# A decoder layer on one core: attention values on small tiles, gate transposes behind them, and new edges at start and end

## The chip, the cores and the metric

The kernel runs on one core of a Trainium2 chip. The metric is device time in microseconds for one execution; lower is better. TensorE multiplies, VectorE (DVE), ScalarE (ACT) and GpSimd (POOL) do the elementwise work, and each has its own in-order queue of instructions; SyncE (SP) issues the DMAs. The engines synchronise by semaphores that the code increments and waits for by hand.

## The reference, cut to what matters

`x` is 8 batches of 256 tokens of 128 features. Three layers follow, each on the normalised `x` and added back to it. The change touches the first and the edges of the third.

```python
# 1: latent attention, H=16 heads, L=64 latents, D=8
k = rope((xn @ W_k.T).reshape(B, T, H, D)); v = (xn @ W_v.T).reshape(B, T, H, D)
gates = softmax((xn @ W_g.T).reshape(B, T, H, L) * scale)       # over the latents
scores = einsum('zhld,bhncd->bhnlc', q, kc) * scale             # 2 chunks n of 128 tokens
scores = where(c <= l, scores, -inf)                            # so only 64 tokens a chunk count
attn = einsum('bhnlc,bhncd->bhld', softmax(scores), vc)         # summed over the 2 chunks
x = x + einsum('bhld,bthl->bthd', attn, gates).reshape(B, T, C) @ W_p.T
# 2: mLSTM mixing with ctx, 4 heads of 32, gates by exp of cumulated logs, RMS norm
# 3: MoE: 2 shared experts, 8 routed, top 2 with a capacity of 640
x = x + sum_e comb[:, e] * (silu(xn @ Wg[e]) * (xn @ Wu[e])) @ Wd[e] + shared(xn)
```

## The kernel before, in words

**Attention (steps 0 to 7, one a batch).** A step t works on batch t and, in the same queues, finishes batch t-1 and prepares t+1. A score tile has 128 rows (two heads of 64 latents) and 1024 columns: 8 head pairs `p`, each with 64 tokens of chunk 0 and 64 of chunk 1. It lies in PSUM `ps1` (two banks); the two gate tiles (128 tokens, 16 heads of 64) lie in `ps0` and `ps2`, smaller things in `ps3` and `ps4` (one bank each).

TensorE's order in `step` (L1234), written out by hand, is: `attn_scores` (mask L1257, scores L1260, in tiles of 64 rows), `gates(0)` (L1243, three split products for each half), `heads(t)` (L1201, the weighted latents of batch t-1, in tiles of 32 columns), `transpose_xn2` of t-2, `gates(1)`, `transpose_xn` of t+1, `transpose_heads`, `transpose_prob` (L1273), `keys_values` of t+1 (L1186 to L1188), `transpose_wn`, `values` (L1280), `project` (L1223), and the transposes of both gate tiles (L1267).

`values` takes the transposed probabilities of each pair as weights (128 tokens by 128 rows) and moves 34 columns of `vaug` over them: for each chunk the 16 value columns of the pair and a column of ones, which gives the softmax's sum, with zeros where the other chunk's tokens stand. fp32 matmuls are done in two records each, fp32 transposes in one.

VectorE's order (L791): statistics of t+2, largest value and subtraction of the scores (`subtract_max`, L765 and L766: s_max, s_sub), moments, the same for gate tile 0, `weights` (L779), the same for gate tile 1, `keys` (L774), then after `at_mm` the reciprocal of the sums (L815), the two normalised halves (L824) with `attn_residual` (L787) between them, statistics of t-1, the latents' sum (L836) and moments. The scores of the next step wait for `at_v`, the second normalised half, since they overwrite `ps1`.

ScalarE's order (L539): `copy_v`, `normalise` for t-2 and t+1 (with POOL's reciprocal root from `scale_bias`, L311), `copy_wu`, `copy_qT`, exponential of the scores (L517), `copy_xnT` (L482: key columns, the rounded copy, the full copy), `copy_pT` (L531), `copy_wnT`, the exponentials of both gate tiles (L480) and the copies of their transposes, `eT` (L537). POOL makes the low part of the split root (L326), the sum of the turned keys (L332), half of the latents (L338) and the two roots.

In the last step (t = 7) the gate rows of the mixing stage are woven in (`transpose_round`, `gates_of`, `log_parts`, `key_log_rows`).

**Mixing (t up to 8)** interleaves scores, decays, values and transposes (`mix_step`, L1411) with the first shared expert matmuls (`first_up`, `second_up`). Its first head matmuls, `heads(B)`, wait for both `eT` of step 7.

**Experts.** Four blocks of four token tiles, each over 8 experts: `up` (L1479), ScalarE's silu (L682), VectorE's product (L963), `down` (L1486), VectorE's weighting (L1046), POOL's sum (L426). The `down` results go to the two halves of `ps2` in turn. For the last block's experts 4 to 7 VectorE adds each weighted tile to `x` itself (`add_weighted`, L1076, L1081), after the sum of the first four (L1107), and the next `down` into the same half waits for it (`yw_v`). Two DMAs then store the last block.

**Start.** SP issues all loads in one row (L261 to L279): x of batch 0, identity, mask, key and value weights, gate matrix `wg`, the two rotations `turn`, the latents `qblk`, x of batch 1, the rest of x, and so on. POOL fills constants, then makes the first root. VectorE splits `wg` into a rounded high part (L747) and a low part (L751), both halves, before `keys(0)`. TensorE keeps itself warm with 16 matmuls on a constant.

## Time and profile before

| | |
|---|---|
| runs | 269.86, 271.71, 271.84 us (median 271.71) |
| profiled execution | 270.04 us, its span 267.9 us |
| granted TensorE clock | 0.998 |
| busy | TensorE 250.7, weight loads 204.8, VectorE 196.4, ScalarE 147.3, POOL 115.4 us |
| attention steps 0 to 7 | 10.9 to 112.7 us of the span |

The profile takes one execution apart: busy time by engine, the chain of work that ended last, groups of instructions by source line, and a timeline. Busy time of an engine that waits for nobody is what counts; an average over the span hides that the stages are bound by different engines. The end of a matmul is modelled, so starts are the safer number.

### The profile page before, as it was taken

How to read it: one execution, taken by the hardware profiler on the slowest of the kernel's cores; microseconds unless marked ns; L12 is line 12 of the kernel's file. 1: busy time of each engine (PE TensorE's matmuls, PEld its weight loads, DVE VectorE, ACT ScalarE, POOL GpSimd, SP SyncE). 2: the span in 40 equal slices, each digit the busy share in tenths (PEclk: the TensorE clock that was granted, in tenths of full speed). 3: DMA queues.
4: the chain of work that ended last, by engine and by line, in shares of the span. 5: the costliest groups of instructions: out<-in, count | busy, mean ns of one | idle time of the engine just before them, and what ended most of it. 6: DMA issues, size and time to landing. Idle time of an engine off the chain costs nothing.

```text
span 267.9 us, 6121 instructions
## 1 busy us (share of the span) xinstructions
PE 250.7 (94%) x2096; PEld 204.8 (76%) x2097; DVE 196.4 (73%) x494; ACT 147.3 (55%) x288; POOL 115.4 (43%) x208
## 2 busy tenths in 40 slices
PE   7789999999999999999999997899999999999993
PEld 2576879797878698766667775788888888889882
DVE  3797988989898878664568983857986475656566
ACT  3267787878887786647567787457221313132320
POOL 6412414144444443621459993950015636354530
PEclk9999999999999999999999999999999999999999
DMA  5998000000000000000000000000000010010101
GB/s 153 302 293 313 2 2 1 2 1 2 0 2 0 2 0 2 0 0 2 2 2 2 2 1 2 1 0 2 0 5 0 0 42 0 0 39 0 39 0 39
DMA packets 8088, 8.46 MB, mean 32 GB/s; under 512 B 1280, under 2 KB 6784, under 8 KB 7936
## 3 DMA queue, kind: packets, MB, share of 16 engines
q1 hardware_dynamic: 8064, 8.14, 9.5%
q8 instruction: 15, 0.25, 0.4%
q14 instruction: 9, 0.07, 0.1%
HBM read 7.09 MB, written 1.05 MB: 30 GB/s over the span
## 4 chain that ended last, share of the span: by engine, by line
PE 76%; DVE 8%; ACT 7%; issue 4%; POOL 4%; DVEq 0%; POOLq 0%; ACTq 0%
PE ps L1479 19%; PE ps L1486 12%; PE ps L1243 8%; PE ps L1280 5%; PE ps L1267 5%; PE ps L1375 4%; PE ps L1201 3%; PE ps L1260 3%; PE ps L1273 2%; ACT s_work L531 2%; PE ps L1354 2%; PE ps L1223 2%; PE ps L1209 1%; PE ps L1341 1%; ACT decay L602 1%
## 5 line engine op out<-in xcount | busy, mean ns | idle before, releaser
L682 ACT ACTIVATE g_sub<-ps 128x512 f32<-128x512 f32 x40 | 23.9, 596 | 56.3 <-PE ps L1479 55.5
L426 POOL TENSOR_TENSOR g_exp<-g_exp 128x512 f32<-128x512 f32 x24 | 30.9, 1288 | 47.9 <-DVE g_exp L1046 46.9
L493 ACT ACTIVATE xn<-x_res,nb,rs 128x128 f32<-128x128 f32 (+1 forms) x48 | 20.5, 485 | 13.7 <-POOL nb L320 13.5
L963 DVE TENSOR_TENSOR g_sub<-ps,g_sub 128x512 f32<-128x512 f32 x20 | 13.8, 688 | 12.5 <-ACT g_sub L682 12.5
L326 POOL TENSOR_TENSOR xn_lo<-xnT,xn_hi 128x256 fp32r<-128x256 f32 x8 | 6.3, 793 | 34.2 <-ACT xnT L487 34.2
L1486 PEld LDWEIGHTS ps<-we_d_s,g_sub 128*128 128x128 f32 x160 | 19.5, 192 | 1.9 <-DVE g_sub L963 1.1
L1486 PE MATMUL ps<-we_d_s,g_sub 128*128 128x128 f32 x160 | 20.0, 276 | 0.9 <-DVE g_sub L963 0.9
L766 DVE TENSOR_TENSOR g_sub<-ps,g_max 128x1024 f32<-128x1024 f32 x16 | 19.6, 1225 | 0.5
L537 ACT COPY eT<-ps 128x1024 f32<-128x1024 f32 x16 | 15.5, 1015 | 7.6 <-PE ps L1267 7.6
L602 ACT ACTIVATE decay<-ps,giT 128x384 f32<-128x384 f32 x32 | 16.8, 580 | 4.7 <-PE ps L1344 4.5
L765 DVE TENSOR_REDUCE g_max<-ps 128x16 f32<-128x1024 f32 x16 | 19.3, 1207 | 0.0
L402 POOL TENSOR_TENSOR rs<-v,mhalf 128x8 f32<-128x8 f32 x8 | 13.4, 1671 | 13.5 <-DVE v L903 13.4
L1046 DVE TENSOR_TENSOR g_exp<-ps,ctxT_s 128x512 f32<-128x512 f32 x28 | 18.2, 683 | 0.2
L1479 PE MATMUL ps<-x_hi,we_g_hi 128*128 (+1 forms) x40 | 17.7, 441 | 0.5 <-DVE s_work L888 0.2
L480 ACT ACTIVATE g_exp<-g_sub 128x1024 f32<-128x1024 f32 x16 | 17.0, 1061 | 1.7 <-DVE g_sub L766 1.2
L319 POOL TENSOR_TENSOR rs<-ve,mhalf 128x2 f32<-128x2 f32 x24 | 17.1, 710 | 1.9
L1280 PEld LDWEIGHTS ps<-vaug,s_work 128*128 128x128 f32 x128 | 14.9, 191 | 3.5 <-ACT s_work L531 3.5
L1280 PE MATMUL ps<-vaug,s_work 128*128 128x34 f32 x128 | 15.8, 279 | 1.7 <-ACT s_work L531 1.6
L1479 PE MATMUL ps<-x_hi,we_u_lo 128*128 (+1 forms) x40 | 15.7, 393 | 0.0
L1479 PE MATMUL ps<-x_hi,we_g_lo 128*128 (+1 forms) x40 | 15.7, 392 | 0.0
L1479 PE MATMUL ps<-x_lo,we_g_hi 128*128 (+1 forms) x40 | 15.7, 392 | 0.0
L1267 PE MATMUL ps<-ident_s,g_exp 128*128 128x128 f32 x128 | 15.5, 273 | 0.1
(238 smaller groups left out, 670.4 us busy)
## 6 DMA issues: line engine op xcount, KB each, us to landing
ctxT_s<-in_ctxT SPq DMA_DIRECT2D x1, 1024.0 KB, 5.0
x_res<-in_x SPq DMA_DIRECT2D x1, 768.0 KB, 7.4
out<-x_res SPq DMA_DIRECT2D x3, 256.0 KB, 2.3
we_g_s<-in_we_g SPq DMA_DIRECT2D x1, 640.0 KB, 5.5
we_u_s<-in_we_u SPq DMA_DIRECT2D x1, 640.0 KB, 6.6
we_d_s<-in_we_d SPq DMA_DIRECT2D x1, 640.0 KB, 8.6
wg<-in_wgT SPq DMA_DIRECT2D x1, 512.0 KB, 3.8
qblk_s<-in_qblk SPq DMA_DIRECT2D x1, 512.0 KB, 5.3
```

Of the source, the lines that this page charges most:

```text
L426: pool.tensor_tensor(acc[:], acc[:] if e > 1 else yw[0][:], yw[e % 2][:], ALU.add).then_inc(acc_p, 1)
L493: ins = act.activation(xn[:, n, :], x[:, t * TT + n, :], ACT.Identity, bias=nb[:, n:n + 1], scale=rs[:, n:n + 1])
L602: act.activation(decay[:, h, :], halves(ps0, h)[:, 0:T + P], ACT.Exp, bias=giT[:, NH * b + h:NH * b + h + 1]).then_inc(d_a, 1)
L682: act.activation(si[par][:], halves(ps0, par), ACT.Silu).then_inc(si_a, 1)
L765: own.step(dve.tensor_reduce(mx, v, AX_X, ALU.max))
L766: tt(dst.rearrange("p (g l) -> p g l", g=n_groups), v, mx.unsqueeze(2).to_broadcast([P, n_groups, L]), ALU.subtract).then_inc(done, 1)
L1046: tt(yw[e % 2], halves(ps2, e).rearrange("p (n c) -> p n c", n=BLK), comb[:, e, bass.ds(k * BLK, BLK)].unsqueeze(2).to_broadcast([P, BLK, ...
L1243: ins = mm(ps[:, 512 * j:512 * j + 512], xp[:, n * P:(n + 1) * P], wp_[:, 512 * j:512 * j + 512], start=(i == 0), stop=(i == 2))
L1267: ins = pe.transpose(ps[:, p * P:(p + 1) * P], g_exp[:, n, p * P:(p + 1) * P], ident[:])
L1280: ins = mm(ps1[:, p * P:p * P + TT * WV], pT[:, p * P:(p + 1) * P], vaug[:, w:w + TT * WV], start=True, stop=True)
L1479: ins = mm(halves(ps, par), w[:, e, :], cols, start=(i == 0), stop=(i == 2))
L1486: ins = mm(ps[:, m * P:(m + 1) * P], hh[slot][:, m * P:(m + 1) * P], we_d[:, e, :], start=(m == 0 and not add), stop=True, skip_group_chec ...
```

## The change

In words, by place:

- `values`: `vaug` is now 32 columns for each pair (16 values, a one, zeros) on rows of both chunks, and stands as weights in tiles of 64 rows and 32 columns, with the transposed probabilities (128 columns) moving: 16 matmuls instead of 8. The result lies transposed in `ps1`; ScalarE copies it (`copy_avT`), and TensorE transposes it back into `ps4` (`transpose_values`), where VectorE reads it. The scores of the next step wait for that copy (`avT_a`) instead of `at_v`.
- The transposes of gate tile 0 stand between `project` and `transpose_values`; those of gate tile 1 stand after the scores of the next step. ScalarE's exponential of tile 0 goes ahead of `copy_xnT`; the two `eT` copies go to the head of the next step.
- VectorE: residual, statistics and moments go ahead of the wait for the values; moments of the second root before the latents' sum.
- The copy `xkT` of the key columns is gone: the key matmuls read them from `xnT`, and the value projection of the two chunks goes to two tiles of 64 columns, so that `copy_v` is one instruction.
- Start: ScalarE issues `wg` and `qblk`; POOL makes the first root ahead of four fills; `keys(0)` comes between the two low halves of `wg`; 14 and 3 warm matmuls instead of 16 and 4. VectorE's loop over steps is unrolled.
- Last step: gates of batch 5 ahead of `transpose_prob`, gate tile 0 ahead of the values, key logs behind them.
- Mixing: the transpose of xn3 of batch 4 goes behind `second_up`.
- Tail: `down` of experts 6 and 7 into `ps3` and `ps4` without a wait; ScalarE scales expert 5 (`ylast`), POOL adds it to the sum of the first four, and VectorE adds experts 4, 6 and 7 and then the sum in two halves.

The diff, cut to its core:

```diff
-            sp.dma_start(wg[:], a["wgT"]).then_inc(wg_ld, 16)
-            sp.dma_start(qblk[:], a["qblk"]).then_inc(q_ld, 16)
 # scalar, behind the table load:
+            act.dma_start(wg[:], a["wgT"]).then_inc(wg_ld, 16)
+            act.dma_start(qblk[:], a["qblk"]).then_inc(q_ld, 16)
...
 # gpsimd
             def attn_step(t, front=True, nxt=True, tail=True):
                 if front:
                     low_part(t + 1)
+                    turn_keys(t + 1)
                 if nxt:
                     scale_bias(var1_v, t + 2, mv1, ve1[:], rs1[:], nb1[:], xn1_a, rs1_p)
                 if front:
-                    turn_keys(t + 1)
                     latents(t)
...
+            scale_bias(var1_v, 0, mv1, ve1[:], rs1[:], nb1[:], xn1_a, rs1_p)
             own.step(pool.memset(zeros[:], 0.0))
...
+            pool.wait_ge(ylast_a, 1)
+            pool.wait_ge(acc_p, (NB - 1) * (E - 1) + E // 2 - 1)
+            pool.tensor_tensor(acc[:], acc[:], ylast, ALU.add).then_inc(acc_p, 1)
 # scalar
-                act.copy(xkT[:].rearrange("c (n t) -> c n t", n=TT), ps3[:, 0:T].rearrange("c (n t) -> c n t", n=TT)[:, :, 0:L])
-                act.copy(xn_hi[:], ps3[:, 0:T])
                 act.copy(xnT[:], ps3[:, 0:T]).then_inc(xnT_a, 1)
+                act.copy(xn_hi[:], ps3[:, 0:T]).then_inc(xhi_a, 1)
...
-                act.copy(va[0:64, :, 0, 0:2 * D], vps[0:64])
-                act.copy(va[64:128, :, 1, 0:2 * D], vps[64:128]).then_inc(v_a, 1)
+                act.copy(vaug[:, :, 0:2 * D], vps).then_inc(v_a, 1)
...
+            def copy_avT(t, tail):
+                act.wait_ge(av_mm, t + 1)
+                if tail:
+                    act.wait_ge(at_mm, t)
+                act.copy(avT[:], ps1[:].rearrange("p (n c) -> p n c", n=TT)[:, :, 0:256]).then_inc(avT_a, 1)
...
             def step(t, tail=True, q=True, rows=False):
                 copy_v(t, tail)
+                if tail:
+                    copy_eT(t - 1, 0, ps0, q)
+                normalise(t + 1, rs1, nb1, xn1, rs1_p, xn1_a)
+                if tail:
+                    copy_eT(t - 1, 1, ps2, q)
                 if q:
                     normalise(t - 2, rs2, nb2, xn2, rs2_p, xn2_a)
-                normalise(t + 1, rs1, nb1, xn1, rs1_p, xn1_a)
+                exp_scores(t, tail)
                 if tail:
                     copy_wu(t)
                 if q:
                     copy_qT(t - 2)
-                exp_scores(t, tail)
+                if tail:
+                    exp_gates(t, 0, False)
                 act.wait_ge(g_mm, 2 * t + 2)
...
                 copy_pT(t, tail)
                 if tail:
                     copy_wnT(t)
-                exp_gates(t, 0, not tail)
+                else:
+                    exp_gates(t, 0, True)
+                copy_avT(t, tail)
                 exp_gates(t, 1, not tail)
-                copy_eT(t, 0, ps0, tail)
-                copy_eT(t, 1, ps2, tail)
...
 # scalar, after the last silu
+            for n in range(BLK):
+                ins = act.activation(ylast[:, n, :], halves(ps2, e)[:, n * P:(n + 1) * P], ACT.Identity,
+                                     scale=comb[:, e, k * BLK + n:k * BLK + n + 1])
+            ins.then_inc(ylast_a, 1)
 # vector, in step
                 if nxt:
                     keys(t + 1)
+                if tail:
+                    attn_residual(t)
+                if nxt == 2:
+                    dve.wait_ge(rs1_p, t + 2)
+                    moments(bn1, mv1, var1_v)
+                if tail:
+                    stats(t - 1, bn2)
                 dve.wait_ge(at_mm, t + 1)
...
-                if nxt == 2:
-                    dve.wait_ge(rs1_p, t + 3)
...
 # vector, last block
+            add_weighted(k, E // 2, halves(ps2, E // 2))
+            add_weighted(k, E - 2, ps3)
+            add_weighted(k, E - 1, ps4)
+            dve.wait_ge(acc_p, k * (E - 1) + E // 2)
+            for i in range(2):
+                part = slice(k * BLK + i * BLK // 2, k * BLK + (i + 1) * BLK // 2)
+                tt(x[:, part, :], x[:, part, :], acc[:, i * BLK // 2:(i + 1) * BLK // 2, :], ALU.add).then_inc(fin_v, 1)
 # tensor
                 def values():
                     pe.wait_ge(pT_a, t + 1)
-                    for p in range(HP):
-                        w = p * TT * WV
-                        ins = mm(ps1[:, p * P:p * P + TT * WV], pT[:, p * P:(p + 1) * P], vaug[:, w:w + TT * WV], start=True, stop=True)
+                    for i in range(2):
+                        for n in range(TT):
+                            for g in range(4):
+                                p, rows = 4 * i + g, slice(64 * n, 64 * n + 64)
+                                ins = mm(value_cols(n)[32 * g:32 * g + 32, i * P:(i + 1) * P], vaug[rows, p, :], pT[rows, p * P:(p + 1) * P],
+                                         start=True, stop=True)
+                    ins.then_inc(av_mm, 1)
+
+                def transpose_values():
+                    pe.wait_ge(avT_a, t + 1)
+                    if tail:
+                        pe.wait_ge(x1_v, t)
+                    for n in range(TT):
+                        for i in range(2):
+                            ins = pe.transpose(ps4[:, 256 * n + i * P:256 * n + (i + 1) * P], avT[:, n, i * P:(i + 1) * P], ident[:])
                     ins.then_inc(at_mm, 1)
 
                 attn_scores()
                 if first:
                     pe.wait_ge(wglo_v, 2)
+                else:
+                    transpose_gates(t - 1, 1, ps2)
...
+                if not nxt:
+                    gates_of(t - 2)
                 transpose_prob()
+                if not nxt:
+                    transpose_gates(t, 0, ps0)
...
                 values()
+                if tail:
+                    project(t)
+                if nxt:
+                    transpose_gates(t, 0, ps0)
+                transpose_values()
                 if not nxt:
                     key_log_rows(0)
-                if tail:
-                    project(t)
-                transpose_gates(0, ps0)
-                transpose_gates(1, ps2)
```

## Rows read from the trace of the kernel before

**Rows 1.** The page: busy time by engine, and the chain's shares.

```profile
PE 250.7 (94%) x2096; PEld 204.8 (76%) x2097; DVE 196.4 (73%) x494; ACT 147.3 (55%) x288; POOL 115.4 (43%) x208
...
PE 76%; DVE 8%; ACT 7%; issue 4%; POOL 4%; DVEq 0%; POOLq 0%; ACTq 0%
```

**Rows 2.** Stages: length, busy by engine PE to POOL, clock, DMA share, GB/s.

```profile
47.06:59.51 12.45, 12.24 (x109) 10.24 (x109) 11.08 (x23) 9.98 (x19) 3.93 (x11) 1.00 0.01 2
10.88:22.34 11.46, 10.20 (x78) 8.63 (x79) 9.44 (x19) 7.04 (x12) 3.93 (x11) 1.00 1.00 317
97.97:112.70 14.73, 14.69 (x126) 12.42 (x125) 10.26 (x20) 10.05 (x22) 7.27 (x14) 1.00 0.00 1
```

**Rows 3.** The chain of step 3: start us, us, what.

```profile
47.45 0.89 PE ps L1260 x16
...
54.26 1.02 ACT s_work L531
...
55.33 1.97 PE ps L1280 x16
57.30 0.53 PE ps L1223 x4
57.83 1.75 PE ps L1267 x16
```

**Rows 4.** The timeline of step 3: start, busy us, engine, line.

```profile
48.39 1.22 DVE L765 TENSOR_REDUCE s_max<-ps 128x16 f32<-128x1024 f32 x1 [0.54 <-PE ps L1260]
...
50.86 0.44 PE L1231 MATMUL ps<-ident_s,xn 128*128 128x128 f32 x2
...
52.18 1.23 DVE L766 TENSOR_TENSOR g_sub<-ps,g_max 128x1024 f32<-128x1024 f32 x1
...
57.13 0.69 PE L1223 MATMUL ps<-wp,wnT 128*128 128x128 f32 x4
57.34 0.26 DVE L815 RECIPROCAL a_rden<-ps 128x16 f32<-128x16 f32 x1 [0.41 <-PE ps L1280]
...
58.77 0.49 DVE L716 BATCH_NORM_STATS2 bn<-x_res 128x6 f32 x2
59.29 0.22 DVE L836 TENSOR_TENSOR lat<-a_n 64x64 f32<-64x64 f32 x1
```

**Rows 5.** Head matmuls of step 3 (L1201): duration ns, first and last start.

```profile
L1201 PE MATMUL ps<-eT,lat x16: 379/379/403, 49.9 to 50.6; 128*32 128x256 f32 x16
```

**Rows 6.** The chain from the last heads to the mixing stage's end.

```profile
113.82 1.07 PE ps L1201 x16
...
146.65 1.44 PE ps L1375 x32
...
164.41 1.81 issue
```

**Rows 7.** The timeline of the start.

```profile
4.27 0.28 POOL L317 TENSOR_TENSOR nb<-mv,minus 128x2 f32<-128x2 f32 x1
...
8.14 1.82 DVE L751 TENSOR_TENSOR wg_lo<-wg,wg_hi 128x512 fp32r<-128x512 f32 x2
...
9.88 0.41 DVE L774 TENSOR_TENSOR k<-ps,turn 128x256 f32<-128x256 f32 x1
```

**Rows 8.** The page: DMA issues, KB each, us from issue to landing.

```profile
wg<-in_wgT SPq DMA_DIRECT2D x1, 512.0 KB, 3.8
qblk_s<-in_qblk SPq DMA_DIRECT2D x1, 512.0 KB, 5.3
```

**Rows 9.** The chain of the tail.

```profile
260.86 1.14 DVE x_res L1081 x4
...
262.04 1.17 PE ps L1486 x8
...
265.07 0.52 DVE x_res L1081 x2
```

**Rows 10.** The page: POOL's sum of two expert tiles.

```profile
L426 POOL TENSOR_TENSOR g_exp<-g_exp 128x512 f32<-128x512 f32 x24 | 30.9, 1288 | 47.9 <-DVE g_exp L1046 46.9
```

More of the change, by code:

```diff
@@ L351, in _ @@
             scale_bias(var1_v, 0, mv1, ve1[:], rs1[:], nb1[:], xn1_a, rs1_p)
+            own.step(pool.memset(zeros[:], 0.0))
+            own.step(pool.memset(sums[:, P:2 * P], -1.0))
+            own.step(pool.memset(ones_f[:], 1.0))
+            pool.memset(ones_b[:], 1.0).then_inc(zero_p, 1)
+            pool.memset(gT[:], 0.0).then_inc(gT_a, 1)
             low_part(0)
@@ L747, in _, with gate_low @@
                 dve.tensor_copy(wg_hi[:, half], wg[:, half]).then_inc(wghi_v, 1)
-            for j in range(2):
+            def gate_low(j):
                 half = slice(512 * j, 512 * j + 512)
@@ L789, in attn_residual, with step @@
                 dve.wait_ge(x1_v, t)
-            def step(t, nxt=2, tail=True):
+            def step(t, nxt=2, tail=True, q=True):
                 first = not tail
-                if nxt == 2 and not first:
-                    stats(t + 2, bn1)
                 subtract_max(ps1, 16, s_max[:], s_sub[:], s_mm, t + 1, None if first else p_a, t, ssub_v)
-                if nxt == 2 and not first:
-                    moments(bn1, mv1, var1_v)
                 subtract_max(ps0, H, g_max[:, 0, :], g_sub[:, 0, :], g_mm, 2 * t + 1, None if first else ge_a, 2 * t - 1, gsub_v)
@@ L835, in step @@
                     dve.wait_ge(wt_mm, t)
-                tt(lat[64:128, :, D:2 * D], a_n[64:128, :, 0, :], a_n[64:128, :, 1, :], ALU.add).then_inc(lat_v, 1)
-                if tail:
-                    moments(bn2, mv2, var2_v)
+                tt(lat[64:128, :, D:2 * D], a_n[64:128, 0, :, :], a_n[64:128, 1, :, :], ALU.add).then_inc(lat_v, 1)
             def scan_rows(i):
@@ L867, in _ @@
                 dve.tensor_copy(dst[:].rearrange("c (g h) -> c g h", g=2), gate_cols(src)).then_inc(kkv_v, 1)
-            with dve.Fori(1, B - 2) as t:
-                own.loop(t - 1, ATTN_DVE_STEPS)
+            step(1, q=False)
+            for t in range(2, B - 2):
                 step(t)
-            own.end(B - 3)
             causal_parts()
@@ L1074, in _, with add_weighted @@
                 experts(k, False)
-            def add_weighted(k, e):
+            def add_weighted(k, e, ps):
                 dve.wait_ge(dn_mm, routed(k, e) + 1)
-                own.wait()
                 for n in range(BLK):
                     xn_ = x[:, k * BLK + n, :]
-                    ins = dve.scalar_tensor_tensor(out=xn_, in0=halves(ps2, e)[:, n * P:(n + 1) * P],
-                                                   scalar=comb[:, e, k * BLK + n:k * BLK + n + 1], in1=xn_, op0=ALU.mult, op1=ALU.add)
-                    if e == E - 1 and n % 2 and n < BLK - 1:
-                        ins.then_inc(fin_v, 1)
-                    elif n < BLK - 1:
-                        own.count(ins)
-                ins.then_inc(fin_v if e == E - 1 else yw_v, 1)
-                if e < E - 1:
-                    dve.wait_ge(yw_v, k * E + e + 1)
+                    own.count(dve.scalar_tensor_tensor(out=xn_, in0=ps[:, n * P:(n + 1) * P],
+                                                       scalar=comb[:, e, k * BLK + n:k * BLK + n + 1], in1=xn_, op0=ALU.mult, op1=ALU.add))
+                own.wait()
             k = NB - 1
@@ L1566, in _ @@
                 experts(k, False)
-            routed_down(NB - 1, E - 2)
-            routed_down(NB - 1, E - 1)
+            down(routed(NB - 1, E - 2), E - 2, (E - 2) % 4, ps3)
+            down(routed(NB - 1, E - 1), E - 1, (E - 1) % 4, ps4)
 def kernel(x, ctx_1024, L0_attn_latent_queries, L0_attn_W_k, L0_attn_W_v, L0_attn_W_g, L0_attn_W_p,
```

117 lines of the change are left out of this document (56 added, 61 removed).

## The prediction, made before the changed kernel ran

> **What bounds the kernel now.** I read the page first: TensorE is busy for 94% of the span, and of the chain that ended last 76% is TensorE's [rows 1]. Then the table by stage: a steady attention step takes 12.45 us, of which TensorE is busy 12.24, VectorE 11.08 and ScalarE 9.98, at the full granted clock; the first step takes 11.46 with TensorE at only 10.20 [rows 2]. The reader is to see that in the steady steps TensorE binds, but VectorE is only 1.4 us behind it, and that the first step is bound elsewhere. Then the chain of one step: TensorE's own queue, left only for ScalarE's copy of the transposed probabilities (54.26 to 55.28), then 1.97 us of values, 0.53 of projection and 1.75 of gate transposes [rows 3]. Since a faster TensorE hands the step to its neighbours, I read VectorE's places in the same step too [rows 4].
>
> **1. The values on small tiles (steps 1 to 6).** Removed: 16 value records with 128-column weights, 1.80 us from 55.33 to the start of the projection at 57.13 [rows 3, 4]. Added: 16 matmuls, 32 records, of 64x32 tiles with 128 moving columns; a ScalarE copy of 128x512, 0.6 (half of the 1.02 of 128x1024 and some latency, [rows 3]), which projection and the transposes of gate tile 0 cover (0.53 + 0.88); and four transposes back, one record each, a quarter of the 16 that take 1.75: 0.44 [rows 3]. The trace shows no 64x32 tile. Bounds for the new value block, V: from below, eight tiles at once at the pace of the transposes, 32 x 0.109 / 8 = 0.44, plus 0.25 to empty the array = 0.7 (the head matmuls start from 49.9 to 50.6 and the next one at 50.86, which is what leaving small tiles costs) [rows 4, 5]; from above, no overlap at all, 32 x 0.109 = 3.5. The nearest row is the mixing stage's 32 records on 128x32 tiles: 1.44 in all, with 256 and 128 columns by halves [rows 6]. The new ones have fewer columns and twice the places, so less than that, but each is still issued. I take V = 1.2.
>
> The Trainium skill (TensorE: Matmul & The Clock Gate, "Wait — 56ns, not 53.3ns?") says that starts of matmuls never come closer than about 25 ns, and about 62 ns apart where the sequencer decodes in microcode. By 62 ns V would be an estimated 2.2 and the whole change near nothing; by 25 ns it would be 1.05. The rows side against the 62: 1.44 over 32 is 45 ns [rows 6].
>
> The V matmul of the keys also moves to two 64-column tiles: 0 to 0.5 us, I take 0.2 (one more leaving of small tiles, beside the wait for the probabilities' copy).
>
> **2. The new cycle of a step.** Three engines now pass one baton, so I add up from one s_max to the next:
> - VectorE: scores and first gate matrix, from 48.39 to 52.18 + 1.23 = 53.41 is 5.02, less 0.07 for the aggregation that moves out: 4.95 [rows 4].
> - ScalarE: the exponential of gate tile 0 now stands ahead of the two root copies and the probabilities' copy: 1.0 (as the 128x1024 copy, 1.02 [rows 3]) + 2 x 0.27 (256 columns, by the same row) + 1.02 + 0.05 = 2.6. To 7.55. TensorE's transposed probabilities are ready for that copy within 0.1 us of it.
> - TensorE: V, projection 0.53, gate transposes 0.88 + 0.02, the new transposes, whose results reach VectorE after 0.63 [rows 3].
> - VectorE: reciprocal to the latents' sum. It was 57.34 to 59.51 = 2.17 [rows 4]; the residual (0.41, as any 128x256 pass [rows 7]) and the statistics (0.49, 0.46 of it in the queue) between them move ahead of it, the moments (0.12) come in: 1.42. Then s_max of the next step.
>
> Sum: 7.55 + V + 1.43 + 0.63 + 1.42 = 11.03 + V, 12.25 with V = 1.2, against 12.45. TensorE by itself would be 12.45 - 1.80 - 0.38 (its wait for the copy) + 0.44 + 0.2 + V = 10.9 + V, so it is no longer the bound, by 0.1. Queued behind ScalarE's moved exponential are the root copies, so the next keys, TensorE's values and POOL's low part; behind VectorE's new wait for the transposes stand the moments of the second root and the latents. Residual and first moments fit ahead of it: they end near 10.5, the transposes at 10.8. Four steady steps give 4 x -0.2 = -0.8, step 1 -0.1, and step 6, with its extra gate rows, -0.3 (some of its own waits go). Together -1.2; with V from 0.7 to 1.44 this is -4.2 to +0.2.
>
> **3. The start.** POOL's root waits for the fill of several constants until 4.27 [rows 7]; without those it starts 0.5 us sooner (0 to 0.7). The key copy goes and the keys start after two root copies instead of three: 0.27 more. VectorE formed both low halves of the split gate matrix (8.14 to 9.96) and only then turned the keys [rows 7]. The gate matrix now comes from ScalarE's queue at about 2.0, when its table is loaded, instead of SP's 3.61; at its 3.8 us it lands near 5.8 [rows 8], and only one low half stands ahead of the keys; these then wait for their matmul, 8.5. POOL follows with the low part of the root (1.25) and the sum of the keys: scores start near 9.45 instead of 10.88 [rows 2], -1.4. The two DMA issues cost ScalarE 0.9 us, between its table load and the root, where it waited. The queries (5.3 us to land, issued about 2.5 now) share their way with the gate matrix and x; at half the engines they land near 8 to 9 [rows 8]. From outside: 0 (they land late) to -1.9. All SP loads behind the two move ahead by 0.9 us.
>
> **4. The first step.** 11.46 before [rows 2], bound by VectorE: both gate tiles, then a wait on POOL's root and the latents, after which the scores of step 1 could start. The new wait is for an older root, and the scores wait for the copy of the values instead of the normalised ones. VectorE 4.95 + 0.5 + 2.5 + 0.4 = 8.4, POOL's keys 0.55, then scores to s_max 1.33 (48.39 less 47.06): 10.3 [rows 2, 4]. -1.1 (0 to -1.4).
>
> **5. The last step.** It starts at 97.97, so its s_max at 99.31, and the last head matmuls at 113.82 [rows 2, 6]: 14.5 us. Now the transposes of step 6's gate tile 1 (0.92) and the gates of batch 5 (0.85, after a wait for qT) stand ahead of the probabilities; values start some 1.8 later. After them project, the new transposes, 1.2 us of key logs, and only then gate tile 1, whose copy (1.0) releases the heads at 15.5. So +1.0 (0 to +1.6).
>
> **6. The mixing stage's end.** TensorE stands 1.81 us before a transpose of xn3 [rows 6] while the second shared "up" (six records of 512 columns, 1.4) lies behind it. With these exchanged the mixed values are transposed 1.3 sooner, but VectorE has other work for half of that. -0.6 (0 to -1.3).
>
> **7. The tail.** The down matmuls of experts 6 and 7 waited for a free bank, expert 6's until 262.04, and VectorE did 16 weighted adds of 0.29, four of each expert [rows 9]. Now they follow at once in ps3 and ps4; VectorE does 12 (three groups of 1.2, from 260.1, the second waiting until 261.5), to 263.9, then two adds of 0.42: 264.8 against 265.6. ScalarE's four scalings of expert 5 (to 262.4) and POOL's add (1.29) are done by 263.75 [rows 10], just in time. -0.8 (0 to -1.0). Without that cover it would be +0.3.
>
> **Sum.** -1.2 - 1.4 - 1.1 + 1.0 - 0.6 - 0.8 = -4.1. Dropped copies on ScalarE (0.27 each), the unrolled loop and three warm matmuls fewer count nothing: they lie beside waits; if the shorter warm row cost the clock, it would show at the start only, 1 us at most. The profiled execution took 270.04 (span 267.9 and 2.1 around it), so 265.9; the median of the three runs is 271.71, so 267.6 from there. The runs of before lie at both levels; I take 267.0.
>
> **The rivals.**
> (a) *Full packing.* V = 0.7: another 6 x -0.5 = -3.0, 264.0. For it: head matmuls overlap nearly fourfold (16 records of 256 columns, 3.5 alone, take 1.0 [rows 4, 5]). Against it: no row below 45 ns a record. VectorE at 11.08 busy leaves room down to 11.5.
> (b) *No change: emptying the array at each change of tile shape.* Four changes a step are new (into and out of values, and of the V matmul). At 0.25 each, beside the 0.45 already counted, it is +0.55 a step, +3.3 in all: -0.8, 270.9 from the median. For it: heads lose 0.25 at their end. Against: entering them costs under 0.1. The Trainium skill says so too (TensorEngine Tiling (Array Packing), "Key Properties": a change of tiling mode drains the engine); the trace agrees for the way out of the heads, with its 0.25 [rows 4, 5], not for the way in.
> (c) *Slower: small tiles of two row halves don't flow.* All else gives -2.9, and each of the six steps loses V - 1.4, so it decides from V = 1.9 on. If the array empties at each of the four groups of four tiles, V = 1.44 + 4 x 0.25 = 2.45: 6 x 1.05 = +6.3, net +3.4, 275.1. Against it: the scores switch between row halves at every matmul without loss, 0.89 for 16 [rows 3].
> (d) *The start doesn't do what it says.* Queries and gate matrix take bandwidth from x and the rotations; keys wait as before and only the steps gain: -2.7, 269.0. For it: at 317 GB/s the first step's DMA share is 1.00 [rows 2].
>
> **How the numbers follow.** Forecast 0.5, (a) 0.2, (b) 0.12, (c) 0.08, (d) 0.1. Faster by over 1% (about what a measurement of this kernel tells from no change) is below 269.0: 0.45 of the forecast, all of (a), half of (d): 0.70. Within 1%: 0.22. Slower: (c), 0.08. Range: from (a) less a little for terms that add up, 262.5, to 271.5, which holds (b) and (d) and leaves (c) out.
>
> **What would show it.** Right: steady steps of 12.1 to 12.4; value records over 1.2 us in 32; VectorE's wait before the reciprocal ended by the new transposes; TensorE with waits before the values; scores at 9.5; heads of batch 7 at 110 to 112; stores at the end 0.8 earlier against the last "up". Wrong: steps of 12.45 or more, with V above 1.4; a wait for qblk or turn at the start; a VectorE wait on POOL's sum in the tail.

## The result, and the profile after

The changed kernel took 268.39 us, median of 9 runs (267.22 to 269.05), against 271.55 (269.72 to 272.03, 9 runs) for the kernel before beside it: ratio 0.9911, 95% interval 0.9884 to 0.9937. The runs of the kernel before lie at two levels, four near 269.9 and five near 271.7 us, so the ratio of the two medians alone would be 0.988. The profiled execution of the changed kernel took 267.67 with a span of 265.9 us, 2.0 less than the span before.

The forecast was 267.0, from a sum of -4.1. The time is below the 269.0 that the prediction took as the border of "faster by over 1%", but the measured ratio is 0.9% faster, just short of it. And two terms of the sum missed by more than 2 us, with opposite signs, so the sum says less for the reasons than it seems.

First the page of the kernel after: busy times, the granted TensorE clock in 40 equal slices of the span (in tenths of full speed), and the engines' shares of the chain that ended last.

```profile
PE 250.5 (94%) x2269; PEld 198.4 (75%) x2270; DVE 195.3 (73%) x491; ACT 147.6 (56%) x284; POOL 117.5 (44%) x208
...
PEclk9799999999999999999999999799999999999999
...
PE 80%; DVE 5%; issue 5%; ACT 4%; POOL 3%; DMA 2%; DVEq 0%; POOLq 0%; ACTq 0%
```

TensorE has the same 94%, with more of the chain than in [rows 1]. New are two slices with a lower clock, the second and the 26th, and 2% of DMA in the chain.

The span cut at the score matmuls (line 1260 before, 1280 after), at the last head matmuls and at the last "up" (starts in us from the chains and timelines of both traces):

| stretch (us) | before | after | change | forecast |
|---|---|---|---|---|
| to the scores of step 0 | 11.27 | 13.65 | +2.38 | -1.4 |
| step 0 | 11.47 | 9.91 | -1.56 | -1.1 |
| steps 1 to 6 | 75.63 | 71.83 | -3.80 | -1.2 |
| last step, to the heads | 15.45 | 16.61 | +1.16 | +1.0 |
| heads to the end of the last "up" | 144.95 | 145.53 | +0.58 | -0.6 |
| from there to the end of the span | 9.13 | 8.37 | -0.76 | -0.8 |

The changes add up to the -2.0 of the span. A steady step, the stretch that answers to [rows 2], in the windows (span, then busy time of PE, PEld, DVE, ACT, POOL, the granted clock, DMA share and GB/s):

```profile
58.90:70.73 11.83, 11.78 (x134) 9.28 (x132) 11.02 (x22) 9.84 (x18) 5.18 (x13) 1.00 0.01 1
```

and its chain, which answers to [rows 3] (start, duration, what):

```profile
65.63 0.87 PE ps L1287 x8
...
66.76 0.05 issue
66.81 0.46 PE ps L1198 x2
...
67.49 0.37 PE ps L1201 x4
67.86 0.60 PE ps L1296 x32
68.46 0.64 PE ps L1237 x4
69.10 0.87 PE ps L1251 x8
69.97 0.44 PE ps L1306 x4
...
70.73 0.89 PE ps L1280 x16
```

The values (line 1296) take 0.60 for 32 records, 19 ns each, from their start to that of the projection. Before, 16 records took 1.80 by the same measure, and the forecast had 1.2. ScalarE's copy of the probabilities is gone from the chain: the keys (1198 to 1201), which stand ahead of the values in the queue, cover it. The only wait of TensorE left in this step's chain is 0.05, ahead of the keys.

The start on VectorE, which answers to [rows 7] (start, duration, what, idle time before it and what ended it):

```profile
5.12 0.49 DVE L735 BATCH_NORM_STATS2 bn<-x_res 128x6 f32<-128x128 f32 x2 [5.12 <-DMA x_res<-in_x]
...
11.68 0.42 DVE L795 TENSOR_TENSOR k<-ps,turn 128x256 f32<-128x256 f32 x1 [2.08 <-PE ps L1201]
...
14.59 1.23 DVE L786 TENSOR_REDUCE s_max<-ps 128x16 f32<-128x1024 f32 x1 [1.22 <-PE ps L1280]
```

ScalarE and its DMA queue in the same stretch:

```profile
0.73 1.28 ACT L436 ACT_TABLE_LOAD   x1 [0.73 <-PEq L1653]
0.76 0.44 ACTq L437 DMA_DIRECT2D wg<-in_wgT  x1
1.23 0.47 ACTq L438 DMA_DIRECT2D qblk_s<-in_qblk  x1
```

The two large loads are issued at 0.76 and 1.23, beside the table load, not behind it as I had put down ("at about 2.0"). The first part of x, issued at 0.73 in both kernels, reaches VectorE at 5.12; in the trace before, the same statistics started at 2.92. The list of DMA issues of the first 12 us shows the small loads caught too (last column: median us from issue to landing):

```profile
wg<-in_wgT ACTq DMA_DIRECT2D x1, 512.0 KB, 4.2
...
ident_s<-in_ident SPq DMA_DIRECT2D x1, 64.0 KB, 4.1
```

That one (the identity) took 2.0 before; wk, the key weights, took 2.1 and now 4.7. Then TensorE in the start, and its clock at both places where the page shows it low:

```profile
9.88 0.59 PE L1198 MATMUL ps<-xnT,wk 128*128 128x128 f32 x2 [0.83 <-ACT xn_hi L486]
...
11.46 1.46 PE L1186 MATMUL ps<-warm 128*128 128x512 bf16 x3
```

and the windows, with the columns of the window above:

```profile
8.00:10.00 2.00, 0.53 (x3) 0.35 (x4) 1.57 (x5) 1.15 (x4) 1.29 (x5) 1.00 1.11 328
10.00:12.00 2.00, 2.00 (x10) 1.17 (x11) 0.33 (x1) 0.00 (x0) 0.61 (x1) 0.52 1.20 364
...
167.00:169.00 2.00, 1.88 (x5) 1.49 (x6) 1.69 (x7) 0.21 (x1) 1.84 (x5) 0.52 0.00 0
169.00:171.00 2.00, 2.00 (x11) 1.81 (x10) 1.69 (x7) 1.23 (x3) 1.92 (x3) 0.62 0.00 0
```

At 10 to 12 us the granted clock was 0.52, nearly all of it at the lower of its two levels (1.2 of 2.4 GHz), after a stretch in which TensorE was busy for 0.53 of 2 us. At 167 to 171 it fell again, after 163 to 167 with TensorE busy for 2.84 of 4 us; there the matmuls of 512 columns took 0.63 each instead of 0.40.

The tail, whose chain answers to [rows 9]:

```profile
257.52 2.69 PE ps L1520 x24
...
260.31 1.14 DVE x_res L1095 x4
...
261.47 0.42 DVE x_res L1095 x2
...
261.99 0.61 DVE x_res L1095 x2
...
262.63 0.42 DVE x_res L1119
263.06 0.34 DVEq L90
```

The down matmuls of three experts run in one piece of 2.69, and no wait for a bank is left.

### The profile page after: what moved, and what is told of

Its sections match the earlier page's. It is cut to its first block, busy times and chain, and to the rows that moved or that the text cites. A ratio compares the mean times of both kernels' runs of the same rounds, so it can differ in the third digit from the quotient of the medians.

```text
span 265.9 us, 6413 instructions
## 1 busy us (share of the span) xinstructions
PE 250.5 (94%) x2269; PEld 198.4 (75%) x2270; DVE 195.3 (73%) x491; ACT 147.6 (56%) x284; POOL 117.5 (44%) x208
## 2 busy tenths in 40 slices
DMA packets 8090, 8.49 MB, mean 32 GB/s; under 512 B 1280, under 2 KB 6784, under 8 KB 7936
## 3 DMA queue, kind: packets, MB, share of 16 engines
q10 hardware_dynamic: 288, 1.05, 1.0%
HBM read 7.09 MB, written 1.05 MB: 31 GB/s over the span
## 4 chain that ended last, share of the span: by engine, by line
PE 80%; DVE 5%; issue 5%; ACT 4%; POOL 3%; DMA 2%; DVEq 0%; POOLq 0%; ACTq 0%
PE ps L1513 21%; PE ps L1520 13%; PE ps L1263 7%; PE ps L1251 5%; PE ps L1407 4%; PE ps L1215 3%; PE ps L1280 3%; PE ps L1287 2%; PE ps L1386 2%; PE ps L1237 2%; DMA x_res<-in_x 2%; PE ps L1296 2%; PE ps L1223 1%; PE ps L1373 1%; ACT decay L614 1%
## 5 line engine op out<-in xcount | busy, mean ns | idle before, releaser
L492 ACT ACTIVATE xn<-x_res,nb,rs 128x128 f32<-128x128 f32 (+1 forms) x48 | 21.1, 487 | 16.2 <-POOL nb L309 16.0
L540 ACT COPY eT<-ps 128x1024 f32<-128x1024 f32 x16 | 16.3, 1019 | 4.0 <-PE ps L1251 3.9
L1251 PE MATMUL ps<-ident_s,g_exp 128*128 128x128 f32 x128 | 17.1, 277 | 0.3 <-ACT g_exp L480 0.3
L1513 PE MATMUL ps<-x_hi,we_u_hi 128*128 (+1 forms) x40 | 16.0, 399 | 0.0
L1513 PE MATMUL ps<-x_lo,we_u_hi 128*128 (+1 forms) x40 | 15.8, 395 | 0.0
```

Source lines behind the costliest of these rows:

```text
L492: ins = act.activation(xn[:, n, :], x[:, t * TT + n, :], ACT.Identity, bias=nb[:, n:n + 1], scale=rs[:, n:n + 1])
L1251: ins = pe.transpose(ps[:, p * P:(p + 1) * P], g_exp[:, n, p * P:(p + 1) * P], ident[:])
L1513: ins = mm(halves(ps, par), w[:, e, :], cols, start=(i == 0), stop=(i == 2))
```

## The experiments

"Kernel 3" is the kernel of experiment 3, and so on. Intervals are 95%. Each ratio is against runs of the kernel before beside it, whose median was 270.29 us for experiments 1 to 4, 270.02 for 5 to 8, 270.52 for 9 to 11 and 270.33 for 12.

### The start: where the two loads stand

**1. The changed kernel once more.** No edit.

> The changed kernel once more, to see what of its start and of its clock belongs to it and what to one execution. Theory (gate matrix and queries, issued at 0.76 us, take the DMA engines from x of batch 0): x of batch 0 lands 4.2 to 4.6 us after its issue again, the first s_max stands at 13 to 15 us. Rival (that execution was unlucky): x lands after 2.2 us as in the kernel before and the first s_max stands near 11. Steps of 11.8 us and a tail of 8.4 us by both; the low clock of 10 to 13 us and of 167 to 170 us may be gone.

Measured: 267.78 us (267.68 to 267.96), ratio 0.989 (0.9856 to 0.9924). The first statistics at 5.32, scores at 13.89, the clock low in the same two slices. The late start repeats.

**2. Both loads back in SP's queue.**

```diff
 # SP
+            sp.dma_start(wg[:], a["wgT"]).then_inc(wg_ld, 16)
             for dst, src in turn_loads:
                 sp.dma_start(dst, a[src]).then_inc(turn_ld, 16)
+            sp.dma_start(qblk[:], a["qblk"]).then_inc(q_ld, 16)
 # ScalarE
-            act.dma_start(wg[:], a["wgT"]).then_inc(wg_ld, 16)
-            act.dma_start(qblk[:], a["qblk"]).then_inc(q_ld, 16)
```

> The changed kernel with gate matrix and queries issued by SP again, at their places of before. Theory: x of batch 0 lands 2.2 us after its issue, the first root is made 0.5 us sooner than in the kernel before, the first s_max stands near 11.0 instead of 14.6, and the kernel is 2.5 to 3.5 us faster than the changed one, 265 us. Rival (the late start comes from something else in the change): x lands late still and the time stays at 268.

Measured: 264.93 us (264.36 to 265.0), ratio 0.9778 (0.9742 to 0.9813). The first statistics start at 2.86 again, and the run is 2.85 us shorter than kernel 1 on the same chip. The place of the loads is the cost. By the one run of experiment 8, about half of it is x that comes late, and the rest the low clock. The first s_max, though, came at 12.43, not at 11.0. One cause is the warm row: its 14 matmuls took 0.43 us each to the end, so x, normalised at 6.32, was transposed only at 7.26.

**3. Both loads on ScalarE, but behind the first part of x.**

```diff
             act.preload_act_table_set("natural_log_exp_and_others")
+            act.wait_ge(x0_ld, 16)
             act.dma_start(wg[:], a["wgT"]).then_inc(wg_ld, 16)
             act.dma_start(qblk[:], a["qblk"]).then_inc(q_ld, 16)
```

> The changed kernel, but ScalarE waits for x of batch 0 before it issues gate matrix and queries. Theory: as the run with SP's issues for x and root, and gate matrix and queries come no later than from SP, so the first s_max stands at 10.5 to 11.5 and the kernel takes 264.5 to 265.5 us. Rival (what hurts is the second ring beside SP's small loads, not x alone): identity, key weights and rotations land late, 4 us after issue, and the first s_max stands at 12 or later.

Measured: 264.75 us (264.45 to 264.97), ratio 0.9777 (0.9743 to 0.9812): 3.0 us shorter than kernel 1, and ahead of it and of the kernel before by more than their spread. Kernel 2 is within 0.2 of it, so waiting for x is no better than SP's queue. Its start on VectorE:

```profile
2.89 0.49 DVE L736 BATCH_NORM_STATS2 bn<-x_res 128x6 f32<-128x128 f32 x2 [2.89 <-DMA x_res<-in_x]
...
8.16 1.21 DVE L771 TENSOR_TENSOR wg_lo<-wg,wg_hi 128x512 fp32r<-128x512 f32 x1
9.54 0.42 DVE L796 TENSOR_TENSOR k<-ps,turn 128x256 f32<-128x256 f32 x1 [0.17 <-DMA turn<-in_rope_sin]
...
12.27 1.22 DVE L787 TENSOR_REDUCE s_max<-ps 128x16 f32<-128x1024 f32 x1 [1.02 <-PE ps L1281]
```

and on TensorE:

```profile
7.88 0.46 PE L1199 MATMUL ps<-xnT,wk 128*128 128x128 f32 x2 [0.83 <-ACT xn_hi L487]
...
8.87 0.82 PE L1187 MATMUL ps<-warm 128*128 128x512 bf16 x3
```

and on POOL:

```profile
10.05 0.83 POOL L322 TENSOR_TENSOR kT<-k 128x128 f32<-128x128 f32 x1 [1.23 <-DVE k L796]
```

Now x and the small loads are on time, but the scores start at 11.32, where they stood before the change (11.27), not 1.4 sooner. The first reason is the gate matrix: it reaches VectorE at 7.48, as in the kernel before (7.46), because behind x it can't be issued sooner than 2.88 and takes 4.6 us. Only one low half stands ahead of the keys now, but it takes 1.21 us and not 0.67, beside POOL's low part of the root (7.88 to 8.82), and then the turn waits 0.17 for rope_sin. The keys are turned at 9.54 instead of 9.88. POOL's sum of them takes 0.83 and not 0.46, for now the second low half runs on VectorE beside it. So the 0.34 is gone again.

**4. The kernel before, with only the two loads moved to ScalarE.** The edit is the reverse of experiment 2, made on the kernel before.

> The kernel before, with only the two loads moved to ScalarE's queue. Theory: x of batch 0 lands near 5.1 instead of 2.9, all that follows the first root starts 2 us later, and the kernel is 1.5 to 2.5 us slower than before (273.5). Rival (the load alone does no harm, the gate matrix came sooner and the keys wait for it): within 0.5 us of before.

Measured: 272.56 us (271.0 to 272.93), ratio 1.0055 (1.0029 to 1.0081), first statistics at 5.34. Alone, this piece makes the old kernel 1.5 us slower by the ratio and 2.3 by the medians, where 1.5 to 2.5 was expected. Part of that is the clock: seven of its ten runs had a granted clock of 0.992 to 0.994, against four of thirteen of the kernel before. Runs with the same clock lie about 1.0 apart (271.1 against 270.2 at 0.998 and more, 272.7 against 271.6 below). With the rest of the change the piece costs 3.

**5. A shorter warm row.** Kernel 3 with WARM = 8 instead of 14: six warm matmuls are left out.

> The run with gate matrix and queries behind x of batch 0, and 8 warm matmuls at the start instead of 14. Theory (the first transpose, ready at 6.3 us, stands behind a row of warm matmuls that takes 0.43 us each and ends near 7): the transpose starts at 6.4, and the first s_max at 11.3 to 11.7 instead of 12.27; the kernel gains 0.5 to 0.9 us. Rival (the row is what raises the clock): the granted clock falls to 0.5 in the key matmuls or the first scores, and the kernel loses 0.5 us or more.

Measured: 265.82 us (265.34 to 266.89), ratio 0.9837 (0.9792 to 0.9882), 1.1 longer than kernel 3. The intervals of the two ratios overlap a little; the runs don't (265.34 at least, 264.97 at most). The transposes came 0.24 sooner, but everything behind them was slow:

```profile
7.91 0.77 PE L1199 MATMUL ps<-xnT,wk 128*128 128x128 f32 x2 [0.83 <-ACT xn_hi L487]
...
9.66 1.46 PE L1187 MATMUL ps<-warm 128*128 128x512 bf16 x3
```

The keys start when they did in kernel 3 and end 0.8 later, the 16 score matmuls take 1.91 against 1.05, and the first s_max comes at 13.64 against 12.27. My theory fell, and the rival holds in kind: with the shorter row TensorE stood for 1.53 us ahead of the transposes and ran keys and scores at half pace. Its sign did not come: the granted clock reads 1.00 there. What the six matmuls hold up is less than what they buy.

### The values and the cycle of a step

**6. Each value matmul issued twice.** Same inputs and same place, with start=True, so the second writes the same result.

```diff
-                                ins = mm(value_cols(n)[...], vaug[rows, p, :], pT[...], start=True, stop=True)
+                                for _ in range(2):
+                                    ins = mm(value_cols(n)[...], vaug[rows, p, :], pT[...], start=True, stop=True)
```

> The changed kernel with each value matmul of a step issued twice (the second overwrites the first with the same numbers), to see what TensorE's time in the value block is worth. Theory (a step is one cycle over VectorE, ScalarE and TensorE, the values are a link of it): the block grows from 0.60 to about 1.2 us and each of the steps 1 to 5 by all of it, 11.83 to 12.4 us. Rival (VectorE alone is the bound, busy 11.02 of 11.83): the steps grow by 0.2 or less.

Measured: 274.48 us, one run. The block grew from 0.60 to 1.40 us (about 1.2 was expected), the step from 11.83 to 12.63 (scores at 50.44, 63.06, 75.69, 88.32). All 0.80 of the block's growth reached the step, so the time of the values counts in full, and VectorE alone is not the bound.

**7. The second root's statistics twice on VectorE.**

```diff
                     stats(t - 1, bn2)
+                    own.wait()
+                    stats(t - 1, bn2)
                 dve.wait_ge(at_mm, t + 1)
```

> The changed kernel with VectorE's statistics of the second norm made twice in each step, ahead of its wait for the transposed values: 0.5 us more VectorE work. Theory (cycle, with VectorE waiting 0.2 us at that place): steps 1 to 5 grow by 0.25 to 0.35 us. Rival (TensorE is the bound, busy 11.77 of 11.83): no growth, below 0.1. Other rival (VectorE alone is the bound): all of it, 0.5.

Measured: 269.67 us, one run; the steps 2 to 5 took 12.00 to 12.06, so +0.17 to +0.23 for some 0.5 us of work more on VectorE. That is between what was named for a VectorE with room and for one that binds: about 0.3 us of the added work found room, the rest lengthened the step.

**8. The value matmuls in another order.** The loop over the row halves is moved inside the loop over the four column groups.

> The changed kernel with the value tiles in another order: the two row halves in turn at each matmul instead of four tiles of one half and then four of the other. Theory (eight tiles at once, the order doesn't matter): the block stays at 0.60 us, 0.55 to 0.7. Rival (a change of row half costs, as my slower case had it): with 16 changes instead of 4 the block grows beyond 0.9 us.

Measured: 266.36 us, one run, block 0.60, step 11.82. Switching between the two row halves costs nothing seen here, so the loss that rival (c) reckoned with does not show. The first statistics were late in this run too (5.16) and the clock was full throughout: so a start that is late by itself, without the low clock, gives about 266.4. Its scores start at 12.90, where those of the changed kernel start at 13.65 and those of kernel 3 at 11.32.

**9. ScalarE's exp of gate tile 0 back at its old place** (kernel 3 with this edit).

```diff
-                if tail:
-                    exp_gates(t, 0, False)
                 act.wait_ge(g_mm, 2 * t + 2)
...
                 if tail:
                     copy_wnT(t)
-                else:
-                    exp_gates(t, 0, True)
+                exp_gates(t, 0, not tail)
```

> The loads behind x, and ScalarE's exp of gate tile 0 behind the copies of pT and wnT again, as before the change. My theory (the cycle of a step runs over s_max, exp, probabilities, keys, values, project and then the transposes of gate tile 0, which now stand in front of the transposed values): the exp (1.06) now comes at about the time that TensorE wants it; with the old place it starts after wnT's copy, some 1.5 to 2.5 us later, so TensorE waits in front of the gate transposes and the step grows from 11.82 by 0.3 to 1.2, six times: run 266.5 to 271. Rival (the exp has slack, ScalarE only swaps two pieces of work): step 11.82 within 0.1, run 264.5 to 265.2.

Measured: 265.09 us (264.79 to 265.17), ratio 0.9791 (0.9746 to 0.9836), step 11.79 (44.46 to 56.25 in the chain), against 264.75 and 11.82. My theory fell: the exp has slack in both places, and moving it earned nothing. So ScalarE's row of exp, root copies and probability copy, on which I had built the middle of the cycle, does not bind here.

### The last step, the mixing stage and the tail

**10. Gate tile 1 ahead of the key logs in the last step** (kernel 3 with this edit).

```diff
 # TensorE, step(B - 1)
                 transpose_values()
                 if not nxt:
+                    transpose_gates(B - 1, 1, ps2)
                     key_log_rows(0)
...
-            transpose_gates(B - 1, 1, ps2)
 # ScalarE, last_step
                 copy_eT(t, 0, ps0, True)
+                copy_eT(t, 1, ps2, True)
                 copy_rows(0)
-                copy_eT(t, 1, ps2, True)
```

> The loads behind x, and in the last step the transposes of gate tile 1 stand ahead of the sums of the key logs, with ScalarE's copy of them ahead of its copy of the rows. My theory (the last step grew by 1.16 because gate tile 1 comes only behind 1.2 us of key logs): the last head matmuls start at 108.4 to 108.7 instead of 109.64, 1.0 to 1.2 sooner; but the rows' scans on VectorE (3.3 us from their copy to the last piece) start 1.1 later and hold back the first decays, which stood 0.7 behind them; so the end moves by -0.6 to +0.3, run 264.1 to 265.1. Rival (the heads wait for something else, such as the latents or the clock): heads at 109.3 or later, and the run slower by up to 1.

Measured: 266.07 us (265.66 to 266.73), ratio 0.9829 (0.9781 to 0.9878), 1.3 slower than kernel 3. TensorE, with its waits:

```profile
108.93 0.24 PE L1177 MATMUL ps<-ident_s,gi 32*128 32x32 f32 x1 [0.45 <-ACT gi L475]
...
109.86 1.07 PE L1216 MATMUL ps<-eT,lat 128*32 128x256 f32 x16
...
112.49 0.32 PE L1374 MATMUL ps<-cm,pick 96*128 96x384 bf16 x1 [0.69 <-POOL dif L382]
```

Gate tile 1 was transposed 1.3 sooner (106.18 against 107.44), but the heads started at 109.86, not at 108.5: in the queue a transpose of gi and the warm matmuls stand ahead of them, and gi's copy now came later. The first decays then waited for POOL's seven passes, which hang on the same copy, and came 0.96 later than in kernel 3. So the outcome is nearer the rival's (heads at 109.3 or later, up to 1 slower): the sooner heads were not had, and the rows' side cost more than I gave it. This profiled span is 1.7 longer than kernel 3's, of which some 0.7 is the clock, which fell in its 26th slice; the two runs at full clock (265.66 and 265.74) are 1.0 longer.

**11. The exchange at the mixing stage's end undone** (kernel 3 with this edit).

```diff
-                if 4 <= t < B:
+                if t >= 4:
                     transpose_xn3(t - 4)
...
                     after()
-                    if t == B:
-                        transpose_xn3(t - 4)
                     transpose_mixed(t - 1)
```

> The loads behind x, and the exchange at the mixing stage's end undone: the transpose of xn3 stands ahead of the second shared up again, as in the kernel before. My theory (the exchange works, and the growth of this stage in the changed kernel came from the clock): TensorE waits about 1.3 us longer before the mixed values of batch 7, of which 0.6 to 1.2 reach the end; last up of the last block starts at 252.4 to 253.1 against 251.85, run at 265.3 to 266.0 against 264.75. Rival (VectorE and ScalarE had other work there, the exchange is worth nothing): 251.85 and 264.75, within 0.3.

Measured: 264.81 us (264.72 to 265.1), ratio 0.9787 (0.9742 to 0.9831); last "up" at 251.87 against 251.85. The exchange is worth nothing, as the rival said, within 0.3. The chain without it:

```profile
160.12 1.82 issue
161.94 0.41 PE ps L1441 x2
162.35 1.39 PE ps L1512 x6
...
164.08 0.27 PE ps L1421 x2
...
166.00 0.20 DVE q L916
```

and with it (kernel 3):

```profile
160.24 1.58 PE ps L1514 x6
161.82 0.24 issue
...
162.47 0.71 issue
163.17 0.58 PE ps L1431 x4
163.76 0.27 PE ps L1421 x2
...
165.48 0.53 DVE n4e L915
```

The wait of 1.8 before the transposes of xn3 gives way to one of 0.71 behind them (the logits at line 1431 need ScalarE's copies of those transposes), so the mixed values are transposed 0.32 sooner (163.76 against 164.08) and not 1.3. VectorE's next chain loses just that on one pass of 0.53 that took 0.18 without the exchange; why it took longer was not tested. Both reach line 916 at 166.0.

**12. The tail undone** (kernel 3 with the tail of the kernel before: the down matmuls of experts 6 and 7 in their old banks, 16 weighted adds on VectorE, nothing of expert 5 on ScalarE). TensorE's part of the edit:

```diff
-            down(routed(NB - 1, E - 2), E - 2, (E - 2) % 4, ps3)
-            down(routed(NB - 1, E - 1), E - 1, (E - 1) % 4, ps4)
+            routed_down(NB - 1, E - 2)
+            routed_down(NB - 1, E - 1)
```

> The loads behind x, and the tail as before the change: the down matmuls of experts 6 and 7 wait for a free bank again, VectorE does 16 weighted adds and no work of expert 5 is on ScalarE. My theory (the tail's -0.76 is this edit and nothing else): the last up starts at 251.85 within 0.3 as before, and from its end to the end of the span it takes 9.1 instead of 8.3, so span 263.6 to 263.8 and run 265.3 to 265.8 against 264.75. Rival (the weighted adds of the last experts are hidden behind the stores in either form): 8.3 within 0.2 and a run of 264.5 to 265.0.

Measured: 265.81 us (265.52 to 265.96), ratio 0.982 (0.9778 to 0.9861), 1.06 longer than kernel 3. From the chain:

```profile
252.24 2.77 PE ps L1509 x12
...
258.29 1.17 PE ps L1516 x8
...
261.31 0.52 DVE x_res L1087 x2
```

The last "up" ends at 255.01 and the span at 264.1: 9.09, where kernel 3 has 8.3. The edit is worth 0.8, as the step said; the last "up" itself ended 0.4 later, in a profiled execution with the low clock in the 26th slice. The one run at full clock, 265.52, is 0.8 longer than kernel 3's.

## Why the prediction was right, and where it was not

The time came out within the range, 268.39 against 267.0, and part of that is luck: the span shrank by 2.0, half of the forecast -4.1, and what the steps gave beyond the forecast (2.6) made up for most of what the start cost beyond it (3.8). Of the signs that the prediction had named for being right, three came: VectorE's wait before the reciprocal (0.24) is ended by the new transposes, the heads of batch 7 start at 112.0, and the tail is 0.8 shorter. Four did not: steps of 12.1 to 12.4 (they took 11.83), values over 1.2 (0.60), waits of TensorE before the values (none), scores at 9.5 (13.65). Step by step:

- **1 and 2, values and cycle: right in kind, one term mis-sized.** V was 0.60, not 1.2, near rival (a)'s 0.7: the rival that the prediction gave 0.2 is what happened in the steps. The four steady steps gave -2.5 together (forecast -0.8), step 1 -0.57 (-0.1), step 6 -0.75 (-0.3). With V = 0.60 my cycle over three engines is 11.63 us and TensorE by itself 11.5; the step took 11.83, and its chain lies on TensorE but for 0.05. So the forecast had the two bounds in the wrong order, though they lay only 0.1 apart: TensorE still binds. Its 0.3 more are the keys' block (0.98 against 0.67, where 0.2 was counted) and the gate transposes, 0.87 + 1.02 now that they stand in two places against 1.75. The cycle through VectorE is the next bound, an estimated 0.2 below: experiment 7 put 0.5 on it and the step went to 12.03, where 11.63 + 0.5 is 12.13; experiment 9 moved ScalarE's part and nothing changed. Experiment 6 put 0.80 on TensorE, and it came out whole.
- **The Trainium skill's 62 ns and 25 ns** (TensorE: Matmul & The Clock Gate, "Wait — 56ns, not 53.3ns?"): neither holds for these tiles. 32 records in 0.60 us are 19 ns a record, and 64 in 1.40 are 22. The rows were right to speak against the 62, and the 25 is no floor for such records here. The prediction also misread its own sum there: by 62 ns, V would have been 1.0 more than its 1.2 in each of six steps, which is 2 us slower than before and not "near nothing".
- **Rival (b), emptying at each change of shape:** four changes at 0.25 would be 1.0 a step. TensorE's own sum was short by 0.3 in all, so no more than that can be such a loss.
- **3, the start: failed.** The step said that the loads are issued at 2.0, behind the table load, and that two loads on another queue share their way with x at no cost to x. They went out at 0.76 and 1.23; x came 2.2 to 2.5 us later, and the small loads ahead of the rotations 2 to 3 us later (experiments 1 to 4). Rival (d) had the mechanism and not its size: it gave the start no gain, and it lost 2.4. Of these some 0.75 is the low clock at 10 to 14 us and the rest the late x (13.65 against 12.90 in experiment 8). With the loads behind x the start still gained nothing: the gate matrix lands at 7.4 in either queue and not at 5.8, and passes of VectorE and POOL that lie beside each other take longer (experiment 3).
- **4, the first step:** -1.56 against -1.1, and right in its mechanism as far as the trace shows it; no experiment isolates it. VectorE works without a pause from s_max (14.59) to the turned keys (22.16), POOL's sum of them follows at 22.66 and the scores at 23.56; the 1.10 us in which VectorE stood for POOL's root is gone. The forecast had 8.4 for VectorE, and it took 8.0.
- **5, the last step:** +1.16 against +1.0. The values start 2.0 later in the step (forecast 1.8) and take 0.67, but TensorE waits 0.61 more for VectorE's residual ahead of the transposes of the values, which write the same bank as the projection. The forecast left that wait out, and its V was 0.5 too large, so the two misses cancel. The rest of the cause, the order of gate tile 1 and the key logs, is only half shown: the transposes moved as reckoned (experiment 10), but the heads did not follow, so the order alone is not the 1.16, and this stays open.
- **6, the mixing stage's end: failed.** The wait of 1.8 was read as time that could be had, 1.3 of it. It moved behind the transposes, and the 0.3 left of it was lost on VectorE (experiment 11). What the stage shows as +0.58 goes with the low clock at 167 to 171 and not with the edit: kernel 3, at full clock and with the exchange, takes 144.96 from the heads to the end of the last "up", the kernel before 144.95.
- **7, the tail:** -0.76 against -0.8, and shown (experiment 12).

"Three warm matmuls fewer count nothing, they lie beside waits" was not tested as such. Experiment 2 shows that the first row does not lie beside a wait there (it held x's transposes for 0.9), and six fewer again cost 1.1 us.

## What to carry to other kernels

Where loads are moved to another engine's queue, read when the queue issues it, and what lands later for them; in this case they did not wait for the engine's first instruction. One wait on the first operand, ahead of two large loads, was worth 3 us of 268, and so was leaving them where they stood. A wait in front of a transpose is worth only what the next wait behind it leaves: look who consumes the result before counting it. And when a forecast sum is right, check its terms by stage; here a miss of +3.8 had been made up to two thirds by one of -2.6.

## What was not expected of the hardware

- DMA issues on ScalarE's queue ran beside its table load (0.76 and 1.23 against 0.73 to 2.01).
- The records of the value tiles, 64x32 in eight places, took 19 ns each (32 in 0.60 us).
- A pass of 128x512 on VectorE took 0.67 us alone and 1.21 beside a POOL pass on the same kind of data (experiment 3); POOL's sum of the keys 0.46 alone and 0.83 beside VectorE. The Trainium skill (SBUF — State Buffer, "SBUF: two separate sides") says that the two share a pair of ports that one of them holds for its whole instruction when VectorE reads two inputs from SBUF and POOL's instruction reads it too. These passes read so on both sides, and the 1.21 and 0.83 agree with it within some 0.15: POOL's pass ended at 8.82, and 0.67 behind that is 9.49, where VectorE's ended at 9.37.
- The warm matmuls took 0.43 us each at first, which is 512 columns at 1.2 GHz, although the granted clock in the windows reads 1.00 there. The Trainium skill (TensorE: Matmul & The Clock Gate, "Wait — 56ns, not 53.3ns?") gives 427 ns for them at the lower clock, and the trace agrees. They go over to twice that pace at a point that differs between executions: near 4.2 in the one of the kernel before and in experiment 9, near 6 in kernel 3, and in experiment 2 not before the row ends at 7.26. In experiment 5 it reads 1.00 too from 7 to 13 us while keys and scores run at half pace. So a 1.00 in this column does not show that the engine runs at full pace; the durations have to be read beside it.
- The granted clock fell to about 0.5 between 9 and 15 us in five of the six profiled executions in which x came late, and in none of the eight in which it came on time. It fell to about 0.5 between 164 and 173 us in six of the fourteen, three of them with an early start. What decides the second fall stays open; it moves the last "up" of an execution by some 0.4 to 0.7 us.
